# A threshold search's counting product in 16-bit floats instead of 32-bit ones

**Trace summary.** One profiled execution on the slowest core, in us unless ns is written; L12 is line 12 of the kernel. 1 busy time (PEld: TensorE's weight loads), 2 busy tenths in 40 slices (PEclk: granted clock), 3 DMA queues, 4 the chain that ended last, 5 costly groups with the idle time before them and its releaser, 6 DMA issues.

```text
span 677.7 us, 9094 instructions
## 1 busy us (share of the span) xinstructions
PE 623.0 (92%) x3064; PEld 383.1 (57%) x3065; DVE 328.7 (48%) x1040; ACT 266.5 (39%) x366; POOL 120.0 (18%) x174
## 2 busy tenths in 40 slices
PE   3999999999999778799998789999989988999998
PEld 1666666666666545699997443334334433435665
DVE  4334231301203687333233868687877887743301
ACT  0211111111111333244441556676666668494321
POOL 0000000000002000255551053330130130033410
PEclk9999998998999799899999989999999999999999
DMA  9992500812300613354224886054353300040141
GB/s 314 358 366 91 187 0 1 280 63 66 125 0 1 222 37 96 107 127 142 70 77 138 193 141 91 6 94 72 62 86 69 67 1 2 2 135 23 54 133 62
DMA packets 49991, 70.52 MB, mean 104 GB/s; under 512 B 7440, under 2 KB 39098, under 8 KB 49546
## 3 DMA queue, kind: packets, MB, share of 16 engines
q1 hardware_dynamic: 47898, 64.45, 34.6%
q0 software_dynamic: 2048, 5.51, 2.8%
HBM read 48.22 MB, written 15.13 MB: 93 GB/s over the span
## 4 chain that ended last, share of the span: by engine, by line
PE 73%; DVE 16%; issue 5%; ACT 3%; DMA 1%; POOL 1%; another core or an unknown queue 0%; POOLq 0%; DVEq 0%; ACTq 0%; SPq 0%
PE ps L920 14%; PE ps L931 13%; DVE arena L2185 8%; PE ps L1490 6%; PE ps L1106 5%; PE ps L1098 5%; PE ps L1472 4%; PE ps L1217 4%; PE ps L1380 3%; PE ps L1229 3%; PE ps L1012 3%; DVE arena L1896 3%; PE ps L1403 2%; PE ps L1142 2%; PE ps L998 1%
## 5 line engine op out<-in xcount | busy, mean ns | idle before, releaser
L1718 ACT ACTIVATE arena<-ps 100x1024 f32<-100x1024 f32 x128 | 124.0, 1021 | 59.2 <-PE ps L1472 59.0
L2185 DVE TENSOR_REDUCE arena<-ps 128x1 f32<-128x400 f32 x256 | 129.2, 564 | 32.1 <-PE ps L1380 31.2
L920 PE MATMUL ps<-xnT,arena 128*128 128x512 f32 x208 | 101.8, 614 | 0.9 <-DVE xnT L1781 0.9
L1526 ACT ACTIVATE arena<-ps 128x512 f32<-128x512 f32 x52 | 31.0, 597 | 175.3 <-PE ps L920 175.3
L931 PE MATMUL ps<-arena 128*128 128x256 f32 x416 | 99.3, 383 | 0.0
L931 PEld LDWEIGHTS ps<-arena 128*128 128x128 f32 x416 | 80.3, 193 | 33.4 <-issue 24.9
L1380 PE MATMUL ps<-arena 97*128 97x400 bf16 x256 | 75.7, 337 | 4.8 <-DVE arena L2185 2.3
L1472 PE MATMUL ps<-arena 100*100 100x512 bf16 x256 | 75.9, 380 | 0.1
L1490 PE MATMUL ps<-arena 100*32 100x512 f32 x512 | 68.6, 604 | 0.6 <-ACT arena L1718 0.6
L1380 PEld LDWEIGHTS ps<-arena 97*128 97x128 bf16 x256 | 20.4, 97 | 76.4 <-DVE arena L2185 49.3
L1781 DVE COPY xnT<-ps 128x512 f32<-128x512 f32 x16 | 10.4, 687 | 100.3 <-PE ps L893 100.3
(11 more groups left out here) (238 smaller groups left out, 694.4 us busy)
## 6 DMA issues: line engine op xcount, KB each, us to landing
arena<-in_W SPq DMA_DIRECT2D x16, 512.0 KB, 9.8
arena<-in_ctxT SPq DMA_DIRECT2D x4, 1664.0 KB, 8.2
arena<-in_ctxN SPq DMA_DIRECT2D x4, 1664.0 KB, 12.5
arena<-arena SPq DMA_DIRECT2D x48, 128.0 KB
last_k_parts<-arena SPq DMA_DIRECT2D x24, 100.0 KB, 1.8
arena<-last_k_parts SPq DMA_DIRECT2D x8, 300.0 KB
x_tok<-in_x SPq DMA_DIRECT2D x4, 512.0 KB, 9.3
xn_rows<-xn SPq DMA_DIRECT2D x4, 512.0 KB
```

Of the source, the lines that this page charges most:

```text
L920: ins = pe.matmul(ps[:, 4 + k % 2, :], ctxT_s[:, b % 2, c, f * P:f * P + P], xnT[:, c, S * b:S * b + S], start=(c == 0), stop=(c == KC - 1))
L1526: act.activation(hid[:, k % 4, :], ps[:, 4 + k % 2, :], ACT.Gelu_apprx_tanh).then_inc(s_a, 1)
L1718: act.activation(pexp2[0:KT, c % 4, :, :], ps[0:KT, 2 + 2 * (c % 2):4 + 2 * (c % 2), :], ACT.Exp).then_inc(f_pe, 1)
L2185: dve.tensor_reduce(nm2[:, m // MU % 2, h, j:j + 1], ps[:, FAST.bank(x), 0:KF], AX.X, ALU.max, negate=True).then_inc(s_by["dve"], 1)
```

**Old kernel.**

| what | value |
|---|---|
| time, median of 3 runs | 677.81 us (676.95 to 678.42) |
| the profiled execution | 679.57 us, with a span of 677.7 us in its trace |
| busy share of the span | PE 92%, PEld 57%, DVE 48%, ACT 39%, POOL 18% |
| the ten rounds | from 228.31 to 258.82 us |
| granted TensorE clock, 224 to 228 us, 231 to 234, 234 to 237 | 0.64, 0.65, 0.78 |
| granted TensorE clock, 237 to 280 us | 1.00 |
| one comparison (L1896, 128x128), median | 342 ns, begun every 0.27 us |
| the load of `same_e` | issued at 13.5 us, landed 6.5 us later |

**Reference program.**

```python
def _L0_ffn_ref(x, Wg, W1, W2):
    B, S, D = x.shape            # 4, 512, 256
    E = Wg.shape[1]              # 8
    T = B * S
    cap = max(1, T // E)         # 256
    xt = x.reshape(T, D)
    probs = jax.nn.softmax(xt @ Wg, axis=-1)
    pT = probs.T
    _, top_idx = jax.lax.top_k(pT, cap)
    sel = jnp.zeros((E, T), dtype=bool).at[jnp.arange(E)[:, None], top_idx].set(True)
    masked = jnp.where(sel, pT, -jnp.inf)
    assigned = sel.any(axis=0)
    tok2exp = jnp.where(assigned, jnp.argmax(masked, axis=0), jnp.argmax(pT, axis=0))
    weights = jnp.take_along_axis(probs, tok2exp[:, None], axis=1)[:, 0]
    out = jnp.zeros_like(xt)
    for e in range(E):
        gate = jnp.where(tok2exp == e, weights, 0.0)
        h = jax.nn.gelu(xt @ W1[e], approximate=False) @ W2[e]
        out = out + gate[:, None] * h
    return out.reshape(B, S, D)
```

**Change tried.**

`counts` becomes a 16-bit float (bf16) view. A new tensor `same_b` holds the pattern as bf16; VectorE copies it from `same_e` once, after `active_chunks()` and before the residual additions of the first layer, and the wait for the two loads (`s_cand`) moves there. The counting product takes `same_b` and `counts`. The counts are at most 128 and the pattern is 0 or 1, both of which bf16 holds exactly. As `counts` now takes 4 words instead of 7, the views placed behind it in the arena (`r16` to `xsT`) lie 3 words lower.

```diff
         same_e = sb("same_expert", [P, P], F32)
+        same_b = sb("same_expert_b", [P, P], BF16)
...
-        prT = view([P]); cand = view([CAND], I32); kept = view([CAND + 1]); counts = view([CAND])
+        prT = view([P]); cand = view([CAND], I32); kept = view([CAND + 1]); counts = view([CAND], BF16)
...
             for r in range(ROUNDS):
                 pe.wait_ge(s_ge, r + 1)
-                pe.matmul(ps[:, 0, 0:CAND], same_e[:, :], counts[:, :], start=True, stop=True).then_inc(s_cnt, 1)
+                pe.matmul(ps[:, 0, 0:CAND], same_b[:, :], counts[:, :], start=True, stop=True).then_inc(s_cnt, 1)
                 if r + 1 < ROUNDS:
                     last_keys(3 + r)
...
             mask_rows()
             active_chunks()
+            dve.wait_ge(s_cand, 32)
+            dve.tensor_copy(same_b[:, :], same_e[:, :])
             for b in range(B):
                 dve.wait_ge(s_mm2, NF * (b + 1))
                 residual(b, b % 2 * 2)
...
-            dve.wait_ge(s_cand, 32)
             dve.wait_ge(s_prT, 1)
             ch.step(dve, dve.tensor_copy(prT[:, :], ps[:, 1, 0:P]))
```

**Outcome.** New time over old: 0.9965, so close to no change.

With the change the kernel takes 677.21 us (median of 22 runs, 674.14 to 679.31). The kernel before, run again beside it, takes 678.75 us (22 runs, 676.95 to 681.54). The ratio is 0.9965, with a 95% interval of 0.9953 to 0.9977: 0.35% faster, which is 2.4 us (1.6 to 3.2); the bare medians lie 1.5 us apart. Laid on the 677.81 us known at the time of the prediction that is 675.4 us; the medians of the later runs lie higher for both kernels.

The account below looks back on a forecast made before the run. The prediction took the search's chain of waits between VectorE and TensorE as the bound. Ten rounds at 0.22 us, less 0.2 us, gave 677.8 - 2.0 = 675.8 us, between 674.8 and 677.0, with a chance of 0.68 for faster by over 0.2%.

Parts of the forecast that it names:

- The search is a chain with nothing hidden in it: Ten search rounds: seven VectorE comparisons, TensorE's counting product, three short VectorE steps alternate; each round shortens by what the product loses.
- The waiting bf16 product takes 0.18 us, and saves 0.22 us a round: Counting product in each search round: one bf16 pass of 0.18 us replaces two float32 passes standing with 0.40 us.
- The weaker case: Counting product: a lone pass still takes 276 ns, saving 0.12 us a round, 676.6 us; chance of within 0.2%: 0.26.
- Ten times 0.22 us, less 0.2 us for the modelled ends, is 2.0 us: Ten search rounds save 2.2 us; 0.2 us is taken off because the trace models the ends of matmuls.
- The second round was to gain as well: Second search round: its counting product stands behind the third layer's products on TensorE, so it gains too; no separate size.
- The copy costs nothing: New 128-column VectorE copy, ahead of 8.98 us of VectorE idle time, its input landed long before: cost zero.
- Nothing behind the search takes the gain back: Behind the search the chain runs through TensorE and token gathers without slack, so the 2.0 us gain reaches the end.
- The strongest rival: Lower-clock stretch lengthens or falls on the experts' matmuls behind the search: costs some 3 us, 679 us; chance of slower 0.06.

**Why the prediction was right.**

The main cause: ten times in the search VectorE stands still until a counting product of 128x128 by 128x7 has ended, and in bf16 VectorE gets it 0.2 us earlier. The search has ten rounds: VectorE counts, TensorE adds the counts up in the counting product, VectorE picks a candidate. The product's stretch in the chain of waits (the work that ended last, followed back) fell from 0.40 to 0.19 us, a round at full clock from 3.03 to 2.83 us, and ten rounds make 2.0 us of the measured 2.4 us (1.6 to 3.2). With everything else of the change in place but the product back in float32, two sets of runs gave 0.9986 (0.9969 to 1.0003) and 0.9994 (0.9972 to 1.0015) of the time before, beside 0.9965 (0.9953 to 0.9977) and 0.9957 (0.9937 to 0.9977) with the change whole. The intervals touch at their edges; the profiles tell the two apart more clearly. The search took 28.48 and 28.18 us with the bf16 product, and 29.91, 30.35 and 30.86 us with the float32 one, the last two with the rest of the change in place.

**The search is a chain with nothing hidden in it.** Right for the rounds at full clock. The comparisons (1.97 us), the product and three short VectorE steps follow one another, and each of these rounds became shorter by just what the product lost. In the second round the product waits for other work of TensorE, as the prediction said.

**The waiting bf16 product takes 0.18 us, and saves 0.22 us a round.** Right within 0.02 us: 179 to 180 ns at full clock, 0.19 us in the chain. The estimate came from a running bf16 product of 8 columns (166 ns) and from a waiting one of 400 columns (0.34 us) less its columns. The float32 product stood there with 0.40 us, made of two passes that partly overlap. The weaker case, a lone pass that still takes 276 ns, did not come about: the pass itself became shorter, and its weight load fell from 189 to 96 ns. How much of the 0.2 us belongs to the second pass and how much to the shorter one, no run here separates. The Trainium skill, page "TensorE: Matmul & The Clock Gate", section "Single matmul latency", gives a latency of (398 + N) / 2.4 ns for a bf16 product at full clock, by which 7 columns are estimated at 169 ns; the trace has 180 ns. Its section "Weight-path perf modes — Fast Weight Load (FWL) and DoubleRow" says that a weight load of 128 columns is read in a wider way when the type is not FP32, and gives about twice the speed; 189 ns for the float32 load against 96 ns agrees with it, and so does a bf16 load of 100 columns elsewhere in the profile before, which took 125 ns.

**Ten times 0.22 us, less 0.2 us for the modelled ends, is 2.0 us.** Right in size, but not for the reason given for the deduction. At full clock the gain is 0.20 us from the start of one product to the start of the next, a distance into which no modelled end enters: the product stands there with 0.19 us where 0.18 was estimated, and the 0.2 us taken off happened to cover that. The second round was to gain as well, since its counting product stands behind products for the third layer on the same engine. It did: behind those products the counting product stands in the chain with 0.05 us in both profiles of the change, and with 0.24 us in both with the float32 product put back. In a single pair of profiles the clock can hide it: in the profiled run of the change those eight products took 3.41 us at half clock, where the profile before had 2.48 us, and from the start of the first counting product to the end of the second it took 3.83 us, where it had taken 3.64 us. So the profiled search as a whole became only 1.4 us shorter (29.91 to 28.48 us from the first comparison to the end of the last product). In a second profile of the same change it was 28.18 us, and with the float32 product put back 30.35 and 30.86 us.

**The copy costs nothing.** Right: 0.20 us, with 8.84 us of idle time soon behind it, and the work after that idle time came no later against the work ahead of the copy.

**Nothing behind the search takes the gain back.** Right. In two profiles of one chip the first experts' matmul began 2.6 us earlier with the change (280.01 us) than with the float32 product put back (282.63 us). Of these, 1.6 us are eight rounds at 2.83 instead of 3.03 us, and 1.05 us the first two rounds, of which some 0.4 us are the product's (an estimate: two more rounds at 0.2 us) and the rest the clock's.

**The strongest rival: with less work between the waits TensorE stays longer at the lower clock, which costs 3 us.** It did not come about as a loss, and the gain isn't a matter of TensorE's load either: with a float32 product added behind each bf16 one, so that TensorE had more work than before the change, the ratio was still 0.9971 (0.9952 to 0.9991) and the later rounds took 2.84 us. The clock did blur the single profiles. The one of the change shows a span 5.1 us shorter. 1.6 us of that come from its first 32 products of the experts, which took 3.81 us where the profile before had 5.44 us; a repeat of the changed kernel had 5.44 us too, and the kernel with the added float32 product 6.67 us. So that part is not the change's. The search accounts for 1.4 us, 0.5 us lie ahead of it, and the rest behind it. Where the 0.4 us between 2.0 and the measured 2.4 us lie can't be told within an interval of 0.8 us to either side; the bare medians are 1.5 us apart, so that 2.0 lies between the two.

**What to carry to other kernels.**

A small product that another engine waits for costs its latency (the time from its start until the waiting engine can go on): with 7 columns, float32 took 0.40 us and bf16 0.19 us, and where the numbers are small integers (here counts up to 128 and a pattern of ones and zeros) nothing is lost by it. Count how often the chain of waits holds such a product, and multiply; the busy share of the engine says nothing about it. With a change of 0.3%, read the rounds or stretches that the change touches, and don't take the difference of two profiled spans: here it was twice the true gain.

**What the runs showed of the hardware.**

Four float32 products chained in each round brought TensorE to half clock in the middle of the search (granted clock 0.50 from 243 to 250 us), right after a round at full clock with four such products and waits for the comparisons between. Four bf16 products in each round did not (1.00 from 238 to 263 us; there the clock fell only behind the search, to 0.56 from 264 to 267 us), nor did one bf16 and one unwaited float32 product (1.00 from 238 us to the end of the search). At half clock the chained float32 product took 0.61 us instead of 0.40, and the eight products of the third layer 3.41 us instead of 1.9. What decides between these cases the runs don't show; but 30 further float32 products cost 18 us in this search, 0.6 us each, where one at full clock costs 0.45 us.

Of bf16 weight loads in the profile before, most of those of 128 columns took 96 to 98 ns and those of 100 columns 125 ns (median). One of 128 columns right behind the float32 counting product took 0.18 us at full clock (at 239.96 us); right behind the bf16 one, after the change, it took 0.10 us.
